# P times V for two heads in one matmul, and its eviction split between ScalarE and VectorE

**Trace summary.** One profiled execution on the slowest core, in us unless ns is written; L12 is line 12 of the kernel. 1 busy time (PEld: TensorE's weight loads), 2 busy tenths in 40 slices (PEclk: granted clock), 3 DMA queues, 4 the chain that ended last, 5 costly groups with the idle time before them and its releaser, 6 DMA issues.

```text
span 3135.3 us, 48856 instructions
## 1 busy us (share of the span) xinstructions
PE 2589.5 (83%) x18032; PEld 1850.9 (59%) x18032; DVE 2187.3 (70%) x2976; ACT 1559.3 (50%) x2429; POOL 1241.2 (40%) x952
## 2 busy tenths in 40 slices
PE   4278888878888888888789888788888888888887
PEld 1147666556676466766377665566673676662555
DVE  5768777357876377775488773678763777744898
ACT  3236555445564455563465553455644555645322
POOL 2015454235553244454254542355532444520243
PEclk7689999799998889997899997999988999979999
DMA  3000000010000010000100000100000100001000
GB/s 99 0 6 26 19 25 20 14 41 26 19 25 20 7 54 19 20 24 20 34 26 19 25 20 13 41 26 19 25 20 7 33 19 25 20 13 32 1 1 14
DMA packets 36508, 72.05 MB, mean 23 GB/s; under 512 B 6655, under 2 KB 21629, under 8 KB 35453
## 3 DMA queue, kind: packets, MB, share of 16 engines
q10 hardware_dynamic: 15360, 47.20, 5.2%
q1 hardware_dynamic: 20988, 22.81, 2.4%
HBM read 21.76 MB, written 1.05 MB: 7 GB/s over the span
## 4 chain that ended last, share of the span: by engine, by line
DVE 32%; PE 30%; issue 22%; ACT 8%; POOL 7%; POOLq 0%; DVEq 0%; DMA 0%; SPq 0%; ACTq 0%
DVE arena L1258 12%; PE bank L446 6%; PE bank L401 6%; DVE arena L1249 4%; POOL arena L1548 4%; DVE arena L1267 3%; DVE arena L1274 2%; PE bank L670 2%; PE bank L510 2%; ACT arena L809 2%; ACT arena L812 2%; PE bank L429 2%; PE bank L375 2%; DVE arena L1248 2%; DVE arena L1276 1%
## 5 line engine op out<-in xcount | busy, mean ns | idle before, releaser
L401 PEld LDWEIGHTS bank<-arena 128*128 128x128 f32 x6144 | 761.6, 204 | 104.5 <-issue 61.7
L401 PE MATMUL bank<-arena 128*128 128x64 f32 x6144 | 768.1, 287 | 41.6 <-DVE arena L1276 32.2
L1547 POOL TENSOR_TENSOR arena<-arena 128x512 f32<-128x512 f32 x192 | 256.2, 1334 | 760.2 <-DVE arena L1258 760.2
L1258 DVE SCALAR_TENSOR_TENSOR arena<-bank,arena 128x512 f32<-128x512 f32 x768 | 522.8, 743 | 12.7
L1539 POOL TENSOR_TENSOR arena<-arena 128x512 f32<-128x512 f32 x192 | 280.7, 1463 | 343.5 <-ACT arena L805 342.9
L1267 DVE COPY arena<-arena 32x1024 f32<-32x1024 f32 x192 | 269.8, 1405 | 143.1 <-POOL arena L1548 141.1
L842 ACT ACTIVATE arena<-bank 64x512 f32<-64x512 f32 x384 | 227.6, 593 | 251.8 <-PE bank L414 249.3
L429 PEld LDWEIGHTS bank<-arena 128*64 128x64 f32 x6144 | 227.3, 156 | 207.1 <-issue 105.9
L1552 POOL TENSOR_TENSOR arena<-arena 128x512 f32<-128x512 f32 x192 | 208.8, 1088 | 351.3 <-DVE arena L1284 351.3
L375 PE MATMUL bank<-arena,blocks_s 128*128 128x512 f32 x384 | 239.7, 715 | 125.1 <-POOL arena L1539 100.0
L1248 DVE SCALAR_TENSOR_TENSOR arena<-arena 128x512 f32<-128x512 f32 x192 | 249.9, 1302 | 117.0 <-ACT arena L812 105.9
(11 more groups left out here) (261 smaller groups left out, 4283.7 us busy)
## 6 DMA issues: line engine op xcount, KB each, us to landing
arena<-arena ACTq DMA_DIRECT2D x96, 384.0 KB, 3.4
arena<-in_wqkv SPq DMA_DIRECT2D x6, 1536.0 KB, 8.2
arena<-arena ACTq DMA_DIRECT2D x96, 96.0 KB, 3.2
arena<-in_wo SPq DMA_DIRECT2D x6, 512.0 KB, 3.8
arena<-in_w SPq DMA_DIRECT2D x6, 341.0 KB
arena<-in_x SPq DMA_DIRECT2D x4, 256.0 KB, 5.2
arena<-in_rot SPq DMA_DIRECT2D x1, 1024.0 KB, 6.6
arena<-in_ew SPq DMA_DIRECT2D x1, 1024.0 KB, 9.0
```

The source lines that it names most:

```text
L401: pe.matmul(bank[5][:, at_:at_ + 64], qbd[:, g % 2, a, hf * UW + wl].rearrange("p h t -> p (h t)"), kb[:, g % 2, a, t0:t0 + 2 * WIN], star ...
L1258: ins = dve.scalar_tensor_tensor(t4[:, o, :], bank[2 * kind + a][:, :], lp[:, gain:gain + 1], tab[:, t, :], ALU.mult, ALU.mult)
L1547: pool.tensor_tensor(dst[:, 0, :], t4[:, 0, :], t4[:, 1, :], ALU.subtract)
```

**Starting point.**

| | before |
|---|---|
| median of 3 runs | 3137.16 us |
| profiled execution | 3137.16 us, span 3135.3 us |
| mean granted TensorE clock | 0.914 |
| PE busy | 2589.5 us (83%) |
| DVE busy | 2187.3 us (70%) |
| ACT busy | 1559.3 us (50%) |
| POOL busy | 1241.2 us (40%) |
| chain that ended last | DVE 32%, PE 30%, issue 22%, ACT 8%, POOL 7% |
| L429, P times V on PE | 255.2 us, 6144 records, mean 243 ns |
| L401, scores on PE | 768.1 us, 6144 records, mean 287 ns |

**Task.**

```python
def attn_layer(x, Wqkv, qs, ksc, Wo):
    q, k, v = split(x @ Wqkv)                 # 16 heads of 64
    q = l2norm(q) * qs
    k = l2norm(k) * ksc
    q = q * cos * scale + rotate_half(q) * sin * scale
    k = k * cos * inv + rotate_half(k) * sin * inv
    out = local_attention(q, k, v)            # windows of 32, each sees itself and the one before
    return out.transpose(0, 2, 1, 3).reshape(b, n, INNER) @ Wo

# in local_attention
sim = jnp.einsum('bhwie,bhwje->bhwij', bq, bk2) * QK_SCALE
sim = jnp.where(mask, -jnp.finfo(sim.dtype).max, sim)
attn = jax.nn.softmax(sim, -1)
out = jnp.einsum('bhwij,bhwje->bhwie', attn, bv2)

for i in range(DEPTH):                        # DEPTH = 6
    x = attn_layer(shift_tokens(x), ...) + x
    x = ffn_layer(shift_tokens(x), ...) + x
```

**Change tried.** Before, P times V is one matmul for each head and pair of windows: 128 keys by 64 rows of output and 64 columns, 16 matmuls for a unit, all into bank 7, and ACT evicts the whole bank in one pass. After, one matmul takes two heads together: 128 rows of output and 128 columns, 8 matmuls for a unit. Half of the product is then a head's values with the other head's probabilities, which nobody reads. The first pair of heads goes to bank 7, the second to bank 6, which the transposed probabilities used alone before. DVE evicts the useful half of bank 7 in two passes of 64 partitions by 256 elements (`o0_out`), ACT that of bank 6 in two such passes (`o1_out`). In DVE's list the eviction of unit u-1 stands at the end of unit u, behind K's tables and rotation in odd units; that of unit 7 stands behind the tables and the rotation of the next sequence's Q. What waited for `o_out` waits for one of the new semaphores or for both; the transposition now waits for `o1_out` of the unit before.

```diff
+        def head_windows(u, h, pair):
+            g, hf = u // 2, u % 2
+            rows = ot[64 * h:64 * h + 64, 2 * g + pair, 256 * hf:256 * hf + 256]
+            return rows.rearrange("p (w q) -> p w q", w=UW)
+        def own_part(n, h):
+            return bank[n][64 * h:64 * h + 64, :].rearrange("p (w h q) -> p w h q", w=UW, h=2)[:, :, h]
...
             def turn(n, u):
                 un = n * UNITS + u
                 pe.wait_ge(s["norm_pool"], after(un + 1))
-                pe.wait_ge(s["pt_out"], after(un))
+                pe.wait_ge(s["o1_out"], after(un))
...
             def attend(n, u):
                 g, hf, un = u // 2, u % 2, n * UNITS + u
                 pe.wait_ge(s["pt_out"], after(un + 1))
-                pe.wait_ge(s["o_out"], after(un))
+                pe.wait_ge(s["o0_out"], after(un))
                 pe.wait_ge(s["v_out"], after((n * GROUPS + g) * 2 + 2))
                 pe.wait_ge(v_shifted[g % 2], (n * (GROUPS // 2) + g // 2) * 32 + 32)
-
-                o = bank[7][:, :].rearrange("p (r m k o q) -> p r m k o q", r=2, m=2, k=2, o=2)
                 for pair in range(2):
+
+                    o = bank[7 - pair][:, :].rearrange("p (m k o c) -> p m k o c", m=2, k=2, o=2)
                     for j in range(4):
-                        for h in range(2):
-                            mm = pe.matmul(o[64 * h:64 * h + 64, pair, j // 2, :, j % 2, :],
-                                           vb[:, g % 2, 1 - j % 2, 2 * hf + j // 2, 128 * pair + 64 * h:128 * pair + 64 * h + 64],
-                                           pts[:, j, :, 64 * pair + 32 * h:64 * pair + 32 * h + 32], start=True, stop=True)
-                mm.then_inc(s["pv_mm"], 1)
+                        mm = pe.matmul(o[:, j // 2, :, j % 2, :],
+                                       vb[:, g % 2, 1 - j % 2, 2 * hf + j // 2, 128 * pair:128 * pair + 128],
+                                       pts[:, j, :, 64 * pair:64 * pair + 64], start=True, stop=True)
+                    mm.then_inc(s["pv_mm"], 1)
...
             def project_out(n, ahead, ks):
...
-                    pe.wait_ge(s["o_out"], after(n * UNITS + UNITS - 2))
+                    pe.wait_ge(s["o0_out"], after(n * UNITS + UNITS - 2))
+                    pe.wait_ge(s["o1_out"], after(n * UNITS + UNITS - 2))
                 if ks[-1] == 7:
-                    pe.wait_ge(s["o_out"], after(n * UNITS + UNITS))
+                    pe.wait_ge(s["o0_out"], after(n * UNITS + UNITS))
+                    pe.wait_ge(s["o1_out"], after(n * UNITS + UNITS))
...
             # ACT
             def heads_out(n, u):
 
-                g, hf = u // 2, u % 2
-                act.wait_ge(s["pv_mm"], after(n * UNITS + u + 1))
-                act.activation(ot[:, 2 * g:2 * g + 2, 256 * hf:256 * hf + 256],
-                               bank[7][:, :].rearrange("p (r t) -> p r t", r=2), ACT.Copy).then_inc(s["o_out"], 1)
+                act.wait_ge(s["pv_mm"], after((n * UNITS + u) * 2 + 2))
+                for h in range(2):
+                    mm = act.activation(head_windows(u, h, 1), own_part(6, h), ACT.Copy)
+                mm.then_inc(s["o1_out"], 1)
...
             # DVE
+            def heads_out(n, u):
+                dve.wait_ge(s["pv_mm"], after((n * UNITS + u) * 2 + 1))
+                for h in range(2):
+                    ins = dve.tensor_copy(head_windows(u, h, 0), own_part(7, h))
+                ins.then_inc(s["o0_out"], 1)
...
             def attention(n, b, first, ahead):
...
+                    if u:
+                        heads_out(n, u - 1)
                     if ahead and u == 5:
                         shifted_lo_v(n + 1)
                 if ahead:
                     tables(pi + 2, Q)
                     rotation(pi + 2, Q)
+                heads_out(n, UNITS - 1)
                 dve.wait_ge(s["y_mm"], after(n + 1))
                 dve.tensor_tensor(xv[:, b, :], xv[:, b, :], bank[4][:, :], ALU.add).then_inc(s["resid_dve"], 1)
```

More of the change, by code:

```diff
@@ L219, in program @@
         pe_s = group("mean_mm var_mm q_mm k_mm v_mm n2_mm s_mm t_mm pv_mm y_mm fg_mm fa_mm fy_mm")
-        act_s = group("ln_sq ln_log ln_rstd sq_act log_act rn_act v_out exp_act pt_out o_out xs_hi_act xv_hi_act placed_act xf_act gelu_act")
-        dve_s = group("ln_xc ln_n ln_out placed_dve max_dve sub_dve sum_dve rec_dve tab_dve mul_dve resid_dve xv_lo_dve xf0_dve hh_dve fres_dve")
+        act_s = group("ln_sq ln_log ln_rstd sq_act log_act rn_act v_out exp_act pt_out o1_out xs_hi_act xv_hi_act placed_act xf_act gelu_act")
+        dve_s = group("ln_xc ln_n ln_out placed_dve max_dve sub_dve sum_dve rec_dve tab_dve mul_dve o0_out resid_dve xv_lo_dve xf0_dve hh_dve fres_dve")
         pool_s = group("split_hi split sqadd rotadd norm_pool xs_lo_pool")
@@ L558, in whole_layer @@
                     if c == 0:
-                        pe.wait_ge(s["o_out"], after(layer * B * UNITS + B * UNITS))
+                        pe.wait_ge(s["o1_out"], after(layer * B * UNITS + B * UNITS))
                     pe.matmul(bank[6][:, :], mean_s[:, :], xf[:, c, :], start=True, stop=True).then_inc(s["mean_mm"], 1)
```

**Effect.** Slower: a run takes 1.7% more time than it did.

| | before | after |
|---|---|---|
| median | 3137.55 us (3136.95 to 3138.06, 4 runs) | 3186.44 us (3181.05 to 3196.5, 4 runs) |
| ratio | | 1.0172, 95% interval 1.0144 to 1.0201 |
| profiled execution, span | 3135.3 us | 3179.2 us |
| mean granted TensorE clock | 0.914 | 0.942 |
| PE busy | 2589.5 us | 2646.0 us |

The kernel got 1.7% slower, although TensorE was granted a higher clock. The executions of the new kernel also scatter more (15 us against 1 us), and three further ones took 3191.80 to 3200.18 us; the profiled one, at 3181.05 us, is the fastest of all seven, so what its trace accounts for is some 5 us less than the difference of the medians.

What follows compares the result with a forecast made beforehand. Inside a sequence DVE mostly sets the pace, together with POOL's rotation adds; at its end PE is on the path. The sum was 3137 + 81 (sequence ends) + 4 (longer P times V) + 10 (unhidden work) = 3232 us, range 3180 to 3270.

Steps and rivals of the forecast that it cites:

- The delay at a sequence's end: At 18 of 24 sequence ends, PE waits for DVE's copies of units 6 and 7: next scores 4.5 us later, 81 us.
- The copies within a sequence: Inside a sequence's units, DVE's copies, 0.8 us a unit, fit mostly into its waits for POOL; 10 us allowed in all.
- TensorE's clock: At sequence ends, PE idling might also drop its clock, which would add time; no size given.
- the longer P times V: At the six sequence ends with no other sequence of the layer behind: the only loss there, about 4 us.
- P times V: On PE, 32 half-width records (1.15 us) become 16 full ones at 1.8 us, 0.7 us more.
- ACT: ACT's eviction in a unit keeps about its 0.6 us as two smaller passes.

**Why the prediction was right on the direction and half wrong in its sum.**

The forecast was 3232 us, slower; measured were 3186.44 us, slower, inside the range. A sequence's attention runs in eight units, a layer has four sequences, and the last of them has no other sequence's work behind it.

The main cause of the slowdown is where two of DVE's copies stand. At the end of a sequence PE's last P times V waits for DVE's copy of unit 6, which stands behind K's rotation, and its last two output projection steps wait for the copy of unit 7, which stands behind the next Q's rotation. With only these two copies moved up in DVE's list the kernel took 3143.56 us instead of 3186.44 us, 43 of the 49 us by which it had become slower. The net figure hides a balance: within the sequences the change costs 31 us more, and the ends of the layers, where the clock stays up, give back some 50 us.

That the time fell into the range is in part luck. The sum put 81 us at sequence ends where the two traces differ by 65 us, 10 us within the sequences where they differ by 31 us, and 4 us more at the layers' last sequences where they got shorter instead; the first two misses nearly cancel, and the third makes up the 46 us between forecast and time.

**The delay at a sequence's end: right.** Forecast was 4.5 us at 18 places, 81 us. Where the clock is full in both traces, the step from unit 7's maximum to the next unit 0's went from 17.04 to 21.08 us, so 4.04 us, or 73 us for 18; summed as they ran, with four steps before slowed to 18.8 us by clock dips of about 7 us, the difference is 65 us. Both waits that were read from the two lists are in the trace, and PE carried the delay on, as said. P times V started 2.28 us later behind unit 7's maximum (9.04 against 6.76 us; 2.25 us were forecast).

**The copies within a sequence: mis-sized.** The forecast held them nearly hidden, 10 us in all. DVE's two copies take 0.85 us a unit (0.8 forecast). At the end of even units they are hidden, as forecast: the steps from there grew by at most 0.02 us, and DVE's wait for POOL before it places the queries fell from 141.1 to 90.4 us. In odd units, where Q's tables had been held up by GpSimd before (1.8 us each), the copies do cost little: the steps from unit 1 and unit 5 grew by 0.1 and 0.3 us, and one of the two tables got shorter, to 1.1 and 0.68 us. But behind unit 3 the first table used to run in 0.69 us; with the copies ahead of it, it takes 1.17 us and the step grows by 1.28 us. Together the sequences that have another behind them grew by 31 us outside their ends. The timeline of one odd unit had been taken for all four. With unit 2's copy moved up too, the step fell back from 11.88 to 10.6 us, and those sequences by 23 us, though the whole kernel by no more than its scatter (3138.41 against 3143.56 us).

The Trainium skill, GPSIMD Engine Reference, section Specifications, says that GpSimd's SBUF interfaces are shared with VectorE, with contention for DVE instructions that have two SBUF inputs. This trace agrees: a table (two SBUF inputs) takes 0.69 us alone and up to 1.78 us beside a GpSimd add, while each copy out of PSUM takes 0.36 to 0.43 us, nearly all of them with GpSimd at work beside them.

**TensorE's clock: the step that failed.** The forecast gave each layer's last sequence 4 us in all for the longer P times V, and said that idle time of PE might drop the clock and add to the time. The opposite happened. In the kernel before, the granted clock fell to 0.50 at unit 4 or 5 of each layer's last sequence, where no other sequence's projections run, and stayed there for 31 to 38 us; 32 score records took 7.09 us instead of 3.68 us. In the changed kernel it fell there as well, but came back within 4 us in all six layers. The last sequences got 35.6 us shorter and the way to their residual add 7.6 us. That it is the matmuls' width, and not the split eviction, shows in two runs. With the half-width matmuls put back and the split eviction kept, the half-clock stretch came back, these two stretches took 50 us more, and the kernel took 3241.69 us, 55 us more. And the kernel before, with its P times V merely issued twice in the last sequences, cut the stretch to about 7 us and took 3096.91 us instead of 3137.07 us. The feed-forward got 7.4 us shorter too, but that is not shown to come from the width: it took 350.0 us with half-width matmuls and the split eviction as well. Measured by the half-width kernel, the split eviction, with its copies at their late places, costs 105 us (3.3%), and the full-width matmuls give 55 us of it back.

At the sequence ends, where the forecast saw PE idling, the clock did not drop more often: it was at 0.50 for a time in 4 of the 18 steps after, and in 10 of them before.

The sign of this was there to be read: the page before had a mean clock of 0.914 on a kernel whose PE was 83% busy, and dips in its clock row (slices at 0.7 and 0.8 where a layer ends). The rows that the prediction rests on come from a sequence with another behind it, and none from the last sequence of a layer.

The Trainium skill, TensorE: Matmul & The Clock Gate, Part 1, says that the throttled clock is the default state and that "activity releases the throttle". In direction the runs agree: the one that only added matmuls went from a mean granted clock of 0.914 to 0.945. Against it stands the half-clock stretch of the kernel before: in it PE was busy for 24.87 of 30.00 us, and the clock stayed at 0.50.

**P times V: about right. ACT: mis-sized, with no effect that shows.** Sixteen full-width records take 1.95 to 2.05 us at full clock where 32 half-width ones took 1.15 us, so 0.8 to 0.9 us more (0.7 forecast). With half-width matmuls the step at a sequence's end stayed 21.08 us, so their length did not set it; with the two copies moved up it does show, as 0.81 us of the 1.4 us that are left of the delay. ACT's share of a unit went from 0.59 to 0.76 us, where no change was forecast, and the transposition's new wait for ACT's eviction, which the forecast left out, ended 8.1 us of PE's idle time in all. What these two cost in time no run separates; the steps from even units, in which ACT does the same work, grew by at most 0.02 us.

**What stays open.** How long the half clock lasts in a layer's last sequence differs between kernels that all have full-width matmuls, and between layers of one execution: within 4 us in the changed kernel; 7 to 17 us with the last two evictions moved up; with unit 2's moved up as well, 7 to 10 us in four layers and 31 us in two. Why was not taken apart. Nor was the scatter of 15 to 29 us of these kernels: with all three evictions moved up the faster executions had the higher mean clock (3122.87 us at 0.946, 3152.33 us at 0.931), but with two moved up executions of 3137.93 and 3163.04 us had the same (0.939 and 0.940).

**What to carry to other kernels.**

An eviction given to an engine with idle time still has to stand at a place in its list where the reader does not wait for it: follow each new semaphore to what the producer does just ahead of it, and do so at the seams between tiles or sequences, not only in the steady state. Read more than one repetition of a unit before calling work hidden: here one odd unit in a sequence had no slack, and it made 23 of the 31 us. Read the granted clock by stage before costing a change to TensorE's work. Where a stage runs at half clock, more matmul time can be shorter wall time, and a change that trims matmuls there can lose more by the clock than it saves, as half-width against full-width matmuls did here (55 us).

**What the runs showed of the hardware.**

- Matmul work whose result nobody needs made this kernel faster: P times V issued twice in 6 of 24 sequences, 3096.91 us against 3137.07 us.
- TensorE can stay at half clock while it is mostly busy: in the stretch before, PE was busy 24.87 of 30.00 us by the stretch's row and the clock stayed at 0.50 all the same.
- Half-width matmuls that go in turn to the two halves of the partitions follow each other much faster than full-width ones: 32 records in 1.15 us against 16 in 2.05 us, for half of the products. The Trainium skill, TensorEngine Tiling (Array Packing), section Performance Considerations, lists a free dimension of 64 on the left-hand side for two-fold column tiling; the 128x64 weights of P times V before have that shape. The pace fits; no run shows in which mode they ran.
